# Window attention on 8 cores: another order of GpSimd's, ScalarE's, VectorE's and TensorE's turns

## What was changed

A projection list of tile 0 and tile 1 is reordered, and the order of calls in a turn changes on four engines. GpSimd's subtractions of slot t go ahead of the multiplications of slot t - 1. TensorE's transposes and weighting go behind the scores and a projection or two, the output products ahead of weighting. ScalarE takes both exponentials first, then two reads, then the copies of the transposes. VectorE takes the first window's addition and maxima ahead of the second's sum. The ring's numbering follows.

```diff
--- before.py
+++ after.py
@@ -58,9 +58,9 @@
 def projections(tile):
 
     if tile == 0:
-        return [("v", 0), ("v", 1), ("q", 0), ("v", 2), ("k", 0)]
+        return [("v", 0), ("v", 1), ("k", 0), ("k", 1), ("v", 2)]
     if tile == 1:
-        return [("q", 1), ("k", 1), ("q", 2), ("k", 2)]
+        return [("q", 0), ("q", 1), ("k", 2), ("q", 2)]
     return [("q", 3), ("k", 3)]
 
 
@@ -85,13 +85,12 @@
     uses = [(kind, 0, n) for kind, n in PROJECTIONS]
     for turn in range(TILES * steps + TILES):
         parts = parts_ahead(turn, steps)
-        uses += parts[0:1]
+        uses += parts[0:3]
+        if output_step(turn, steps) is not None:
+            uses.append(("out", output_step(turn, steps)))
         if 0 <= turn - BEHIND < TILES * steps:
             uses.append(("o", turn - BEHIND))
-        uses += parts[1:2]
-        if output_step(turn, steps) is not None:
-            uses.append(("out", output_step(turn, steps)))
-        uses += parts[2:]
+        uses += parts[3:]
     return {use: number for number, use in enumerate(uses)}
 
 
@@ -349,10 +348,10 @@
 
             for turn in turns:
                 half_sums(turn - 1, 1)
+                below_max(turn, 0)
+                below_max(turn, 1)
                 probabilities(turn - 1, 0)
                 probabilities(turn - 1, 1)
-                below_max(turn, 0)
-                below_max(turn, 1)
 
         @block.scalar
         def _(act):
@@ -436,13 +435,15 @@
 
             for turn in turns:
                 exps(turn - 1, 0)
+                exps(turn - 1, 1)
+                read_part(part_ahead(turn, 0))
+                read_part(part_ahead(turn, 1))
                 transposed(turn - BEHIND, 0)
-                exps(turn - 1, 1)
                 transposed(turn - BEHIND, 1)
-                read_part(part_ahead(turn, 0))
+                read_part(part_ahead(turn, 2))
                 read_o(turn - BEHIND)
-                for which in range(1, 5):
-                    read_part(part_ahead(turn, which))
+                read_part(part_ahead(turn, 3))
+                read_part(part_ahead(turn, 4))
 
         @block.vector
         def _(dve):
@@ -550,18 +551,19 @@
             for turn in turns:
                 step, tile = divmod(turn, TILES)
                 sums(turn - 1, 0)
+                read_part(part_ahead(turn, 0))
+                add_positions(turn, 0)
+                maxima(turn, 0)
                 sums(turn - 1, 1)
                 inverses(turn - 1)
-                read_part(part_ahead(turn, 0))
-                add_positions(turn, 0)
                 add_positions(turn, 1)
-                read_part(part_ahead(turn, 1))
-                maxima(turn, 0)
                 maxima(turn, 1)
-                finish(output_step(turn, STEPS))
                 if tile == 1 and step + 2 < STEPS:
                     normalise_x(step + 2)
-                for which in range(2, 5):
+                for which in range(1, 3):
+                    read_part(part_ahead(turn, which))
+                finish(output_step(turn, STEPS))
+                for which in range(3, 5):
                     read_part(part_ahead(turn, which))
 
         @block.tensor
@@ -678,15 +680,16 @@
                 last.then_inc(ring_filled, 1)
 
             for turn in turns:
+                project(part_ahead(turn, 0))
+                scores(turn)
+                project(part_ahead(turn, 1))
                 transpose_p(turn - BEHIND, 0)
                 transpose_p(turn - BEHIND, 1)
-                project(part_ahead(turn, 0))
-                scores(turn)
+                project(part_ahead(turn, 2))
+                output(output_step(turn, STEPS))
                 weigh(turn - BEHIND)
-                project(part_ahead(turn, 1))
-                output(output_step(turn, STEPS))
-                for which in range(2, 5):
-                    project(part_ahead(turn, which))
+                project(part_ahead(turn, 3))
+                project(part_ahead(turn, 4))
 
 
 def by_window(half):
```

## The program it belongs to

```python
# x: (4, 192, 192, 64) float32; windows of 8x8 tokens, 8 heads of 64, shift 4
def attention(x, Wq, Wkv, Wo, bo, pos_emb):
    x = roll(x, (-4, -4)); x_inp = x.reshape(nw, 64, 64)
    q = x_inp @ Wq; k, v = split(x_inp @ Wkv)          # 64 -> 512 each
    sim = einsum('bhid,bhjd->bhij', q * SCALE, k) + pos_emb
    out = einsum('bhij,bhjd->bhid', softmax(sim), v)
    return roll((out.reshape(nw, 64, 512) @ Wo + bo).reshape(b, h, w, c), (4, 4))

y = x + attention(group_norm(x, groups=32), ...)       # statistics over a whole image
```

## Baseline

| | us |
|---|---|
| time, median of 3 runs | 652.12 |
| the profiled execution's own time | 652.86 |
| its span, slowest core | 651.1 |
| PE busy (TensorE, matmul) | 540.0 (83%) |
| DVE busy (VectorE) | 419.8 (64%) |
| ACT busy (ScalarE) | 391.8 (60%) |
| POOL busy (GpSimd) | 353.7 (54%) |
| GpSimd's wait ahead of the half sums, from 100 to 620 us, for exponentials | 109.7 |
| TensorE's weight loads' wait there, for the copies of o | 36.8 |

### One profiled run, no edit

The page is one execution under the profiler, slowest core; times in us unless marked ns, Lnnn a source line. Parts: engine busy times, 40 slices in busy tenths (PEclk is TensorE's granted clock), DMA queues, the critical chain, the costliest instruction groups (busy, mean ns, idle before and its releaser), DMA issues.

```text
span 651.1 us, 33172 instructions; the slowest of 8 cores (644.8 to 651.1 us)
## 1 busy us (share of the span) xinstructions
PE 540.0 (83%) x14696; PEld 402.8 (62%) x14696; DVE 419.8 (64%) x812; ACT 391.8 (60%) x773; POOL 353.7 (54%) x366
## 2 busy tenths in 40 slices
PE   0038789999989999899989999988899689998875
PEld 0014566766766676576676677676576566775764
DVE  3754776766876676576676677677476465775650
ACT  0025487676667667567657767657467376666542
POOL 0000666656755756656665666666466456655761
PEclk9999999999999999999999999999899899999986
DMA  8962565655555556565563556555546455563530
GB/s 231 320 206 50 94 113 100 113 113 116 78 110 123 83 105 96 94 119 110 85 126 91 88 116 113 117 79 106 115 60 98 95 83 112 84 91 95 72 55 14
DMA packets 45903, 69.51 MB, mean 107 GB/s; under 512 B 6208, under 2 KB 43072, under 8 KB 45760
## 3 DMA queue, kind: packets, MB, share of 16 engines
q1 hardware_dynamic: 44064, 66.08, 54.0%
q10 hardware_dynamic: 1696, 1.31, 0.8%
HBM read 24.90 MB, written 4.72 MB: 45 GB/s over the span
## 4 chain that ended last, share of the span: by engine, by line
issue 49%; POOL 38%; DMA 5%; PE 4%; ACT 1%; DVE 1%; POOLq 1%; SPq 0%; ACTq 0%; DVEq 0%
POOL e_in L329 18%; POOL probs L347 12%; POOL e_half L339 8%; DMA k_sb<-x_ch 5%; PE ring L588 1%; ACT v_tok L394 1%; DVE stats L460 1%; PE ring L675 1%; PE ring L573 1%; PE ring L599 1%; POOLq L207 0%; SPq L285 0%; PE pt_ps L640 0%; PE ring L658 0%; ACT e_sb L412 0%
## 5 line engine op out<-in xcount | busy, mean ns | idle before, releaser
L329 POOL TENSOR_TENSOR e_in<-s_pos,row_max 128x512 f32<-128x512 f32 x144 | 154.2, 1092 | 105.4 <-DVE row_max L515 105.3
L599 PE MATMUL ring<-xn,w_qkv 64*64 64x192 f32 x3072 | 167.2, 333 | 21.9 <-ACT o_sb L432 10.2
L347 POOL TENSOR_TENSOR probs<-e_sb,row_inv 128x512 f32<-128x512 f32 x144 | 147.2, 1044 | 59.1 <-DVE row_inv L532 59.1
L599 PEld LDWEIGHTS ring<-xn,w_qkv 64*64 64x64 f32 x3072 | 102.2, 133 | 88.0 <-ACT o_sb L432 38.5
L496 DVE COPY k_sb<-ring 128x384 f32<-128x384 f32 x192 | 97.4, 548 | 87.8 <-PE ring L599 87.7
L412 ACT ACTIVATE e_sb<-e_in 128x512 f32<-128x512 f32 x144 | 90.7, 631 | 86.2 <-POOL e_in L329 86.1
L339 POOL TENSOR_TENSOR e_half<-e_sb 128x256 f32<-128x256 f32 x72 | 52.5, 730 | 119.0 <-ACT e_sb L412 119.0
L432 ACT ACTIVATE o_sb<-ring 128x512 f32<-128x512 f32 x144 | 78.2, 595 | 61.0 <-PE ring L658 60.3
L385 ACT ACTIVATE q_sb<-ring 128x384 f32<-128x384 f32 x192 | 84.0, 495 | 30.7 <-PE ring L599 30.3
L658 PE MATMUL ring<-pt_sb,v_sb 64*64 64x64 f32 x4608 | 88.2, 221 | 14.1 <-issue 10.1
L420 ACT ACTIVATE pt_sb<-pt_ps 128x512 f32<-128x512 f32 x144 | 85.2, 592 | 15.4 <-PE pt_ps L640 15.2
(11 more groups left out here) (32 smaller groups left out, 230.5 us busy)
## 6 DMA issues: line engine op xcount, KB each, us to landing
v_sb<-v_tok SPq DMA_DIRECT2D x384, 96.0 KB
k_sb<-x_ch SPq DMA_DIRECT2D x18, 512.0 KB, 9.0
x_in<-x_steps SPq DMA_DIRECT2D x48, 192.0 KB, 5.3
res<-x_out SPq DMA_DIRECT2D x24, 192.0 KB, 5.0
out<-y_sb SPq DMA_DIRECT2D x24, 192.0 KB, 4.1
w_qkv<-wkv ACTq DMA_DIRECT2D x2, 256.0 KB, 10.5
w_qkv<-wq ACTq DMA_DIRECT2D x2, 128.0 KB, 8.9
pos_raw<-pos ACTq DMA_DIRECT2D x2, 128.0 KB, 7.5
```

Of the source, the lines that this page charges most:

```text
L329: pool.tensor_tensor(e_in[:, w], s_pos[:, w], row_max[:, w, :, None].broadcast_to([P, HEADS, L]), ALU.subtract).then_inc(sub_made, 1)
L347: pool.tensor_tensor(probs[:, par, :, w, :], e_sb[:, par, w], row_inv[:, par, w, :, None].broadcast_to([P, HEADS, L]), ALU.mult).then_inc( ...
L599: last = mm(banks_of(use)[st][w * DH:(w + 1) * DH, i * SET_TOK:(i + 1) * SET_TOK], w_qkv[r, col:col + DH], xn[r, step % 2, w * SET_TOK:(w ...
```

## Forecast, written ahead of the run

It took a GpSimd-VectorE-ScalarE ring to pace the old loop and TensorE's bank waits to cost more after: 0.7 to 1.4 us over 24 steps, 17 to 34 us, taken as 19, giving 671 us, range 635 to 694.

## Measured

New time over old: 1.0394, so slower.

The changed kernel takes 683.53 us (median of 4 runs, 673.06 to 691.18) against 652.76 us (4 runs): the ratio is 1.0394, with a 95% interval from 1.022 to 1.0568. It is slower. Of both sides only undisturbed runs enter the ratio, two of after (677.5 us on average) and three of before (651.8 us).

The account below looks back on a forecast made before the run.

Parts of the forecast that it names:

- The waits that the prediction named: TensorE, per step: about 1 us each in tiles 0 and 1 for transpose copies, 0.5 to 0.8 for o, about 1 for k.
- GpSimd and its ring: Waits over GpSimd, VectorE and ScalarE, 7.2 us against 7.4 us a turn, pace the loop before; the change breaks this.
- The wait for k in tile 1: Last q product waits about 1 us for the k bank, read behind VectorE's maxima and 1.03 us normalisation.
- ScalarE's copies of the transposes: Two 0.63 us exponentials and up to two reads precede them; weighting waits about 1 us in tile 0, 1 in tile 1.
- The waits for o ahead of v: TensorE waits 0.5 to 0.8 us for o's bank ahead of the third v and the last q.
- The wait of the output products for a read of q: Tile 2: output products wait for a q read now behind both exponentials; no size given.
- The prediction's 22.3 us a step: Loop before the change: a step of three turns takes about 22.3 us, 7.4 us a turn.
- 23 to 23.7 us for after: Loop after the change: predicted step in place of 22.3 us, 0.7 to 1.4 us more over 24 steps.
- The rival, 622 us: Reads come in time, about 0.4 us a turn kept, 30 us over 75 turns; chance 0.20 for faster by over 2%.

## Afterwards

### Why the prediction came out right, and which of its steps missed

**The measured outcome and its cause.** The kernel went from 652.76 to 683.53 us, ratio 1.0394. The main cause is VectorE's order: its reads of k banks stand behind both maxima and, in tile 1, the normalisation, while TensorE's next use of the bank pair waits for them (1.66 us in tile 1, 0.34 and 0.41 us in the others). The delay comes back to VectorE over ScalarE's read and the exponentials, so the step follows that ring. At granted clock 1.00 the mean step grew from 23.69 to 24.32 us; with only these reads moved ahead of the second maxima and the normalisation it was 23.76 us, and the kernel took 662.62 us, ratio 1.0119 (1.0049 to 1.019). On cores whose mean clock was 0.98 or more these reads are the whole loss: the median core took 647.0 us before, 659.9 and 661.4 us in two sets of executions after, and 646.6 us with the reads moved. The rest of the measured time is clock: every execution of the changed kernel had cores with a mean clock under 0.96, in both profiled ones by long stretches at 0.81, those at about 0.94 took 670 to 671 us, and the slowest core counts.

**Direction and size.** The forecast was 671 us in a range of 635 to 694, slower by 19 us, from 0.7 to 1.4 us more a step. The mean step grew by 0.78 us, 18.7 us over 24 steps, but 0.63 us (15 us) at full clock; what brought it into the forecast's range was the clock, which the forecast did not have. The median time grew by 31 us in one set of runs, and the ratio was 1.0294 in another. The agreement of the size is in part luck. The waits that the prediction named come to 3.5 to 3.8 us a step, and nothing in it says how they become 0.7 to 1.4 us. Of them about 2.4 us for k and 0.3 us for o were found. They cost 0.63 us only, as other waits went: the weight loads of TensorE waited 68.2 us for reads of banks between 100 and 620 us before, and 78.3 us after.

**That GpSimd and its ring (half sum, multiplications, subtractions, exponential, next half sum) stop binding: held.** The wait for the row's inverses ahead of the multiplications, 59.1 us over the whole execution before, is 0.8 us after, and that of the exponentials for the subtractions 2.1 us in place of 86.1. But the prediction told this as the work of GpSimd's order, with multiplications leaving the way to the exponentials. With that order alone in the kernel before, the time was 877.52 us, 1.34 times: transposes, then scores, then maxima, subtractions and multiplications formed a new ring. It is the scores ahead of the transposes on TensorE that break it; the order on GpSimd put back alone, with all else as changed, still made the kernel slower (705.73 us). This the prediction did not see.

**The wait for k in tile 1: right in its place, too small.** It was put at about 1 us, behind the maxima and the 1.03 us normalisation and with a copy of 1.01 us. It is 1.66 us; the normalisation itself took only 0.67 us. The waits for k in the other two turns, 0.41 and 0.34 us, were not named.

**ScalarE's copies of the transposes, about 1 us each in tile 0 and tile 1: wrong.** No wait of TensorE for them is listed between 100 and 620 us after the change. ScalarE, whose exponentials hardly wait for the subtractions any more, has the copies done in time (in a turn of tile 1 they take 1.12 us from 401.40, and weighting, which begins with the first of them, starts at 402.19). What stands in their place in tile 0 is the wait for k, 0.41 us. The waits for o ahead of v came true only in part: 6.8 us over 520 us, some 0.3 us a step in place of 0.5 to 0.8, and none for the last q. The wait of the output products for a read of q, which the prediction named without a size, did not come: none is listed there.

**The step itself was misread.** The prediction's 22.3 us a step was the distance of two groups of subtractions that do not begin with the same window; counted from output products to output products it is 24.14 us on average and 23.69 us at full clock. So a turn is 7.9 us, and GpSimd's ring, added up to 7.2 us and held against a turn of 7.4 us, did not fill it. Its 23 to 23.7 us for after was low too (24.05 us median at full clock, 24.32 us mean). The two errors largely cancel in the difference.

**The rival, 622 us if ScalarE's and VectorE's reads of the banks come in time and 0.4 us a turn of the freed ring is kept:** the reads do come nearly in time with the k reads moved ahead, and the step at full clock is then 23.26 us by the median, 0.25 us below the 23.51 us of before, and 23.76 us by the mean, no less than the 23.69 us of before. In this kernel the freed ring was worth no more than that. TensorE's remaining waits, for banks and for the probabilities, and its own work stand close behind; that these are the bound was not tested.

**The clock, in no term of the prediction.** In the profiled execution after, the mean granted clock of the eight cores is 0.934 against 0.983, and a step takes 25.96 us at 0.81 against 24.04 at 1.00. Such stretches met all cores in that execution and only four of eight in a repeat, where an untouched core took 655.3 us. They add to the time where they come, up to 11.5 us on the core that was slowest. The step at full clock had grown without them. Low clocks came far more often after the change: a core with a mean clock under 0.96 was in all nine executions of the changed kernel, in nine of eleven with the k reads moved, and in three of twenty of the kernel before that ran beside the experiments. In the profiled executions of the kernel before and of that with the reads moved, no core was at 0.81 between 100 and 620 us.

**What stays open.** What in the new order brings the stretches at 0.81 is not settled. Cores with a mean clock under 0.96 came in nine of eleven executions with the k reads moved too, which leaves 0.34 of the 1.66 us of waiting; yet with that wait filled by products that nothing uses they came in one of four only. How the named waits of the prediction would add up to its sum stays open as well.

### What to carry to other kernels

When four engines run in-order lists that feed each other, list for each bank or buffer who frees it and what stands ahead of that call in the freeing engine's turn; moving a product in one list without moving its reader costs the wait of everything ahead of the reader (0.67 us of normalisation, 0.69 us of maxima here). Breaking one ring is worth only the distance to the next, and a swap on one engine must be tried in thought on the whole circle: GpSimd's, alone, made the kernel 34% slower, and with its companions it helped by 0.67 us a step. Read a period between like events, the same call of the same tile, and average it over many steps.

### What the runs showed of the hardware

The granted clock stood at 0.81, between the levels of 1.2 and 2.4 GHz, for a long stretch: 158 us on one core, which had been at 1.00 for over 70 us and whose TensorE had waited at most 1.51 us at a time in the 20 us before. Cores went in pairs: 0 and 1 fell together at 226 us, 2 and 3 before 50 us, 4 and 5 at 180 us, 6 and 7 at 498 us. The Trainium skill, page "TensorE: Matmul & The Clock Gate", section "Seeing it yourself", tells of a peak-current limiter that takes the whole die to 13/16 of the clock, which is 0.8125, once three of its cores run dense matmuls. By that level the trace agrees (0.81); that a whole die goes at once it does not bear out, since cores 2 and 3 were at 0.81 while cores 0 and 1 were at 1.00. The stretch of 158 us ended while the same steps went on.

VectorE's normalisation of 128x768 elements took 0.67 us when GpSimd was idle at its start, 1.03 us beside subtractions and 1.35 us beside multiplications. In the first case it was GpSimd that paid: the subtraction that began 0.16 us behind it took 1.41 us in place of 1.04. The Trainium skill, page "SBUF — State Buffer", section "Who interferes with whom", says that a VectorE operation of this kind can take a port pair that it shares with GpSimd, and that the one that comes first keeps it while the other waits. The trace agrees, with 0.67 and 1.41 us one way round and 1.35 and 2.04 us the other.
